# Reversed context and its turns placed among the opening's normalised quarters; the plain context turned last

## What was changed

- ScalarE reverses the first half of ctx between the second and third normalised quarter, instead of after the fourth. After the quarters it copies CRT's four quarters, then the first two of CT, makes lessb and the gates' tanh, and copies the last two of CT behind them.
- TensorE turns XN's and ctx's first two quarters, then CR's first two, then XN and CR in turn; the skip sums follow. Ctx's last two quarters are turned between the first and the second head of the convolution. CR's turns go to banks 6, 7, 0, 1 and the skip sums to banks 6, 7, 2, 3. A wait for all skip products stands ahead of the second head.
- VectorE makes hskip after the statistics, and each half of XN * CR as soon as its half is there: the first ahead of the reversal of the second half, the second between the last two VT copies.
- The warm-up products between the turns are two groups of two instead of three.
- The semaphore of the turns of ctx and CR is parted from that of XN.

```diff
@@ -44,6 +44,8 @@
 
 SYM = HALF * HEAD + HALF * HALF
 CBANK = (2, 3, 4, 5)
+
+RBANK, KBANK = (6, 7, 0, 1), (6, 7, 2, 3)
 
 SBANK = ((0, 1, 2, 3), (4, 6, 7, 5))
 DBANK = (2, 3, 0, 1)
@@ -234,6 +236,8 @@
         s_tp0 = sem("turned_in_psum0")
         s_tp = [s_tp0] + [sem(f"turned_in_psum{n}") for n in (1, 2, 3)]
         s_tv = [sem(f"turned{n}") for n in range(4)]
+        s_cps = sem("ctx_in_psum")
+        s_rps = sem("reversed_ctx_in_psum")
         s_ct = sem("ctx_turned")
         s_crt = sem("reversed_ctx_turned")
         s_vc = sem("v_times_ctx")
@@ -664,10 +668,13 @@
                 return XN[:, b, :].rearrange("c (t m) -> c t m", t=LT)
 
 
-            normed(0, lambda b: forward(b)[:, :, ::-1])
+            for q in range(2):
+                normed_quarter(0, lambda b: forward(b)[:, :, ::-1], q)
             act.wait_ge(s_in["ctx0"], 16)
             act.activation(CR[:, 0:4, :, :], CN[:, 0:4, :].rearrange("c b (t m) -> c b t m", t=LT)[:, :, :, ::-1],
                            ACT.Copy).then_inc(s_rev[0], 1)
+            for q in range(2, 4):
+                normed_quarter(0, lambda b: forward(b)[:, :, ::-1], q)
 
             def out_of_psum(n, dst, q, first, bnk, done):
 
@@ -696,15 +703,20 @@
                     logits(3)
 
 
+            def ctx_out(landed, dst, q, bnk, done):
+                act.wait_ge(landed, q + 1)
+                act.activation(turned_out(dst, q), turned_in(bnk), ACT.Copy).then_inc(done, 1)
+
             for q in range(4):
-                out_of_psum(0, CT, q, q + 1, 4 + q, s_ct)
-            for q in range(4):
-                out_of_psum(0, CRT, q, 8, q, s_crt)
+                ctx_out(s_rps, CRT, q, RBANK[q], s_crt)
+            for q in range(2):
+                ctx_out(s_cps, CT, q, 4 + q % 2, s_ct)
             act.wait_ge(s_in["cst"], 16)
             act.activation(lessb[:, :], K[:, K_LESS:K_LESS + P], ACT.Copy).then_inc(s_less, 1)
             act.wait_ge(s_in["small"], 32)
             act.activation(gt[:, :], gin[:, :], ACT.Tanh).then_inc(s_gates, 1)
-
+            for q in range(2, 4):
+                ctx_out(s_cps, CT, q, 4 + q % 2, s_ct)
             act.wait_ge(s_rev[1], 1)
             act.wait_ge(s_crt, 4)
             act.activation(CRTH.rearrange("p (n t b) c -> p n t (b c)", n=HALVES, t=LT),
@@ -987,27 +999,31 @@
             def v_out_of_psum(quarters):
                 for q in quarters:
 
-                    dve.wait_ge(s_tp[0], 2 * q + 1)
+                    dve.wait_ge(s_tp[0], q + 1)
                     dve.tensor_copy(turned_out(VT, q), turned_in(q)).then_inc(s_tv[0], 1)
 
 
             norm_stats(0, lambda q: dve.wait_ge(s_in["x" + str(q // 2)], 16))
+            dve.wait_ge(s_in["cst"], 16)
+            dve.wait_ge(s_in["small"], 32)
+            dve.tensor_scalar(hskip[:, :], K[:, K_HEAD:K_HEAD + P], skipc[:, 0:1], None, ALU.mult).then_inc(s_vc, 1)
             v_out_of_psum((0, 1))
+            CRf = CR.rearrange("c b t m -> c b (t m)")
+
+            def v_times_ctx(half):
+                b = slice(4 * half, 4 * half + 4)
+                dve.wait_ge(s_xn[0], 4 * half + 4)
+                dve.wait_ge(s_rev[half], 1)
+                dve.tensor_tensor(XS[:, b, :], XN[:, b, :], CRf[:, b, :], ALU.mult).then_inc(s_vc, 1)
+
+            v_times_ctx(0)
 
             dve.wait_ge(s_in["ctx1"], 16)
             dve.tensor_copy(CR[:, 4:8, :, :], CN[:, 4:8, :].rearrange("c b (t m) -> c b t m", t=LT)[:, :, :, ::-1]
                             ).then_inc(s_rev[1], 1)
-            v_out_of_psum((2, 3))
-
-            dve.wait_ge(s_xn[0], B)
-            CRf = CR.rearrange("c b t m -> c b (t m)")
-            for half in range(2):
-                b = slice(4 * half, 4 * half + 4)
-                dve.wait_ge(s_rev[half], 1)
-                dve.tensor_tensor(XS[:, b, :], XN[:, b, :], CRf[:, b, :], ALU.mult).then_inc(s_vc, 1)
-            dve.wait_ge(s_in["cst"], 16)
-            dve.wait_ge(s_in["small"], 32)
-            dve.tensor_scalar(hskip[:, :], K[:, K_HEAD:K_HEAD + P], skipc[:, 0:1], None, ALU.mult).then_inc(s_vc, 1)
+            v_out_of_psum((2,))
+            v_times_ctx(1)
+            v_out_of_psum((3,))
 
             dve.wait_ge(s_in["kp1"], 32)
             dve.tensor_tensor(kpt[:, PAD:PAD + 1], kpt[:, PAD:PAD + 1], dt1[:, :], ALU.add).then_inc(s_d1, 1)
@@ -1015,7 +1031,7 @@
             for q in range(4):
                 b = slice(2 * q, 2 * q + 2)
                 dve.wait_ge(s_skip, q + 1)
-                dve.tensor_tensor(XS[:, b, :], bank(4 + q).rearrange("c (b l) -> c b l", b=2), CRf[:, b, :],
+                dve.tensor_tensor(XS[:, b, :], bank(KBANK[q]).rearrange("c (b l) -> c b l", b=2), CRf[:, b, :],
                                   ALU.mult).then_inc(s_skc, 1)
 
             def combine(a, query):
@@ -1355,11 +1371,13 @@
 
         @block.tensor
         def _(pe):
-            def turn_quarter(n, src, q, bnk):
-
+            def turn_four(src, q, bnk):
                 for k in range(4):
                     last = pe.transpose(PS[:, bnk, P * k:P * k + P], src(2 * q + k // LT, k % LT), ident)
-                last.then_inc(s_tp[n], 1)
+                return last
+
+            def turn_quarter(n, src, q, bnk):
+                turn_four(src, q, bnk).then_inc(s_tp[n], 1)
 
             def keep_warm(bnk, count):
 
@@ -1377,17 +1395,41 @@
             pe.wait_ge(s_const, 1)
             keep_warm(0, WARM_START)
             pe.wait_ge(s_in["cst"], 16)
+            def turn_ctx(q):
+                pe.wait_ge(s_in["ctx" + str(q // 2)], 16)
+                if q >= 2:
+                    pe.wait_ge(s_ct, q - 1)
+                turn_four(half_of(CN), q, 4 + q % 2).then_inc(s_cps, 1)
+
+            def turn_reversed(q):
+                pe.wait_ge(s_rev[q // 2], 1)
+                if q >= 2:
+                    pe.wait_ge(s_tv[0], q - 1)
+                turn_four(lambda b, t: CR[:, b, t, :], q, RBANK[q]).then_inc(s_rps, 1)
+
+            def skip_sums(q):
+                pe.wait_ge(s_vc, 2 + q // 2)
+                if q < 2:
+                    pe.wait_ge(s_crt, q + 1)
+                else:
+                    pe.wait_ge(s_tv[0], q + 1)
+                pe.matmul(bank(KBANK[q]), hskip[:, :], XS[:, 2 * q:2 * q + 2, :].rearrange("c b l -> c (b l)"),
+                          start=True, stop=True).then_inc(s_skip, 1)
+
+            turn_normed(0, 0)
+            keep_warm(7, WARM_V)
+            turn_ctx(0)
+            turn_normed(0, 1)
+            turn_ctx(1)
+            keep_warm(7, WARM_V)
+            turn_reversed(0)
+            turn_reversed(1)
+            turn_normed(0, 2)
+            turn_reversed(2)
+            turn_normed(0, 3)
+            turn_reversed(3)
             for q in range(4):
-                turn_normed(0, q)
-                if q < 3:
-                    keep_warm(7, WARM_V)
-                pe.wait_ge(s_in["ctx" + str(q // 2)], 16)
-                turn_quarter(0, half_of(CN), q, 4 + q)
-            for q in range(4):
-                pe.wait_ge(s_rev[q // 2], 1)
-
-                pe.wait_ge(s_tv[0], q + 1)
-                turn_quarter(0, lambda b, t: CR[:, b, t, :], q, q)
+                skip_sums(q)
 
             def route(n, rw, rows, q, bnk):
                 pe.wait_ge(s_tv[2 * n + 1], q + 1)
@@ -1424,12 +1466,6 @@
                     turn_logits(q)
 
 
-            pe.wait_ge(s_vc, 3)
-            pe.wait_ge(s_ct, 4)
-            for q in range(4):
-                pe.matmul(bank(4 + q), hskip[:, :], XS[:, 2 * q:2 * q + 2, :].rearrange("c b l -> c (b l)"),
-                          start=True, stop=True).then_inc(s_skip, 1)
-
             def convolve_head(a, i, u):
                 h = GROUP * i + u
                 pe.wait_ge(s_T[a][u], 16 * (i + 1))
@@ -1445,7 +1481,11 @@
                 pe.matmul(bank(y + 1), far, early, start=False, stop=True).then_inc(s_conv[a], 1)
 
             def convolve():
-                for u in range(GROUP):
+                convolve_head(0, 0, 0)
+                for q in range(2, 4):
+                    turn_ctx(q)
+                pe.wait_ge(s_skc, 4)
+                for u in range(1, GROUP):
                     convolve_head(0, 0, u)
                 with pe.Fori(1, H // GROUP) as i:
                     for u in range(GROUP):
```

## What the kernel has to compute

```python
# x, ctx: (8, 128, 256); 16 heads of 8 channels
def _L0_xattn_ref(v, k, bias, x1, x2, num_heads):   # v = layernorm(x), x1 = x2 = ctx
    kv = vr[:, :, :, None, :] * x2r[:, :, None, :, :]        # 8x8 pairs in each head
    y = irfft(rfft(kv, n=2L) * rfft(k, n=2L))[..., :L]       # causal convolution over l
    y = y + kv * skip
    out = jnp.einsum('bhijl,bhil->bhjl', y, x1r)
x = x + jnp.tanh(g_xattn[0]) * _L0_xattn_ref(_layernorm(x), L0_xattn_k, fside_S2_0, ctx, ctx, 8)
x = x + jnp.tanh(g_ffn[0]) * ...     # mixture of experts, 8 experts
x = x + jnp.tanh(g_xattn[1]) * ...   # second convolution, with ctx as k and v
x = x + jnp.tanh(g_ffn[1]) * ...     # mixture of experts, 64 experts
```

## Baseline

| | us |
|---|---|
| median of 3 runs | 502.27 |
| lowest and highest | 502.26, 502.34 |
| the profiled execution's own time | 501.96 |
| its span in the trace | 500.1 |
| TensorE busy in the span | 468.7 (94%) |
| granted TensorE clock, mean | 0.982 |
| TensorE busy in 0 to 20 us | 15.07 |
| TensorE busy in 23 to 70 us | 46.74 of 47.00 |
| granted clock in 0 to 20 and in 23 to 70 us | 0.91, 1.00 |

### Its profile

One profiled execution on the slowest core, in us unless ns is written; L12 is line 12 of the kernel. 1 busy time (PEld: TensorE's weight loads), 2 busy tenths in 40 slices (PEclk: granted clock), 3 DMA queues, 4 the chain that ended last, 5 costly groups with the idle time before them and its releaser, 6 DMA issues.

```text
span 500.1 us, 7791 instructions
## 1 busy us (share of the span) xinstructions
PE 468.7 (94%) x1987; PEld 344.1 (69%) x1990; DVE 332.7 (67%) x500; ACT 227.0 (45%) x495; POOL 267.3 (53%) x300
## 2 busy tenths in 40 slices
PE   6999999989998886669999999998999999999995
PEld 3644454545567866458888888886788888888884
DVE  3679983322224698167998997667778677777773
ACT  3600006323333763654555554645564455555552
POOL 4487422760006996832655557635656555565650
PEclk9999999999999997988999999999999999999999
DMA  7299210212214551124655554433565555555441
GB/s 234 79 361 372 71 43 2 84 63 85 84 59 120 134 159 48 51 73 131 176 162 165 165 159 137 152 111 108 175 193 165 166 175 161 161 161 158 160 128 45
DMA packets 52258, 67.99 MB, mean 136 GB/s; under 512 B 7018, under 2 KB 32522, under 8 KB 52236
## 3 DMA queue, kind: packets, MB, share of 16 engines
q1 hardware_dynamic: 43264, 55.60, 37.4%
q10 hardware_dynamic: 8204, 10.03, 5.9%
q0 software_dynamic: 768, 2.10, 1.4%
HBM read 61.38 MB, written 6.32 MB: 135 GB/s over the span
## 4 chain that ended last, share of the span: by engine, by line
PE 74%; DVE 8%; issue 6%; POOL 4%; DMA 3%; ACT 3%; SPq 0%; DVEq 0%; ACTq 0%; POOLq 0%
PE PS L1671 16%; PE PS L1672 15%; PE PS L1673 15%; PE PS L1555 5%; DVE Y L1183 3%; PE PS L1573 3%; PE PS L1443 2%; PE PS L1445 2%; PE PS L1444 2%; DVE OT L1188 2%; PE PS L1361 2%; DMA CN<-ctx 2%; POOL WL L605 2%; PE PS L1399 1%; POOL xsort L548 1%
## 5 line engine op out<-in xcount | busy, mean ns | idle before, releaser
L605 POOL TENSOR_TENSOR WL<-WR,WH 128x256 fp32r<-128x256 f32 (+1 forms) x128 | 153.2, 1218 | 122.0 <-ACT WH L809 122.0
L1671 PE MATMUL PS<-XH,WH 128*128 128x512 f32 x256 | 102.1, 399 | 4.9 <-POOL WL L605 4.7
L1672 PE MATMUL PS<-XL,WH 128*128 128x512 f32 x256 | 100.7, 394 | 0.0
L1673 PE MATMUL PS<-XH,WL 128*128 128x512 f32 x256 | 100.7, 393 | 0.0
L1252 DVE TENSOR_TENSOR TK<-SI,WB 128x512 f32<-128x512 f32 x64 | 83.1, 1299 | 8.1 <-DMA WB<-wtok 1.7
L867 ACT ACTIVATE HI<-TK 128x512 fp32r<-128x512 f32 x64 | 40.5, 633 | 89.4 <-DVE TK L1252 89.4
L809 ACT ACTIVATE WH<-WR 128x256 fp32r<-128x256 f32 (+1 forms) x128 | 64.7, 520 | 15.1 <-PE PS L1673 15.0
L1256 DVE TENSOR_TENSOR LO<-TK,HI 128x512 fp32r<-128x512 f32 x64 | 45.3, 709 | 34.0 <-ACT HI L867 33.8
L1671 PEld LDWEIGHTS PS<-XH,WH 128*128 128x128 f32 x256 | 48.7, 190 | 16.6 <-POOL WL L605 6.0
L1673 PEld LDWEIGHTS PS<-XH,WL 128*128 128x128 f32 x256 | 48.8, 190 | 10.5
L1672 PEld LDWEIGHTS PS<-XL,WH 128*128 128x128 f32 x256 | 48.8, 191 | 9.8
(11 more groups left out here) (170 smaller groups left out, 712.1 us busy)
## 6 DMA issues: line engine op xcount, KB each, us to landing
WR<-w SPq DMA_DIRECT2D x64, 256.0 KB, 2.7
WB<-wtok SPq DMA_DIRECT2D x128, 128.0 KB, 2.9
WR<-w SPq DMA_DIRECT2D x64, 128.0 KB, 2.4
GU<-gu ACTq DMA_DIRECT2D x8, 512.0 KB, 7.1
TW<-kp1d SPq DMA_DIRECT2D x32, 128.0 KB, 3.0
TW<-kp SPq DMA_DIRECT2D x16, 128.0 KB, 5.9
DN<-dn ACTq DMA_DIRECT2D x8, 256.0 KB, 7.6
xsort<-zero ACTq DMA_DIRECT2D x1, 1920.0 KB, 9.9
```

The source lines that it names most:

```text
L605: pool.tensor_tensor(WL[:, u, w], WR[:, u, w], WH[:, u, w].bitcast(F32), ALU.subtract).then_inc(s_wl[part], 1)
L1671: pe.matmul(dst, high, xh, start=start, stop=False)
L1672: pe.matmul(dst, high, xl, start=False, stop=False)
L1673: return pe.matmul(dst, low, xh, start=False, stop=stop)
```

## Expected

TensorE's path to the convolutions was taken as the bound: first convolution 2.5 us earlier, 0.87 us given back for deferred turns, net 1.65 us at the second, carried without gaps to 500.6 us, range 500.0 to 502.2.

## Measured

About level: a run takes 0.46% less time than it did.

The kernel after is faster: 499.41 us in the median of 20 runs, against 501.91 us in 20 runs of the kernel before beside it. The ratio is 0.9954, with a 95% interval of 0.9939 to 0.9970, so about 2.3 us are gained (1.5 to 3.1); the two medians lie 2.50 us apart. The profiled execution took 498.16 us, its span is 496.4 us, and its mean granted clock is 0.993, where before it was 0.982, so the two traces are compared at the end of the heads, which both reached at full clock, and not at the end of the span.

The account below looks back on a forecast made before the run.

Parts of the forecast that it names:

- main mechanism: Opening: reversed context ready while ScalarE waits for the statistics, hskip and first product in VectorE's idle time; skip sums from 17.0 us.
- an earlier first convolution: TensorE's opening: the first convolution starts near 20.5 us instead of 23.0, 2.5 us earlier.
- 0.87 us given back behind it: Behind the first convolution: two deferred turns of the context give back 0.87 us of the earlier start.
- The times of the opening: Before the heads: skip sums 17.0 to 20.5 us, first convolution 20.5, skip products' end 22.0, CT whole 24.7.
- The gain at the second convolution: TensorE, second head: starts near 23.95 us instead of 25.6, net 1.65 us earlier.
- the last skip sum was to be held by VT's last copy: End of the skip sums: the last waits for VT's last copy, put at 18.35 us, and the sums end at 20.5.
- from the first convolution on, TensorE runs without a gap: Convolution heads: TensorE never idles, 2.58 us a head, so a shift of the start should carry to the end.
- its strongest danger: Zero store and weight loads some 7 us later bunch with Toeplitz loads; one late, some 3 us of stalls, 503.6 us.

## Looking back

### Why the prediction had the main mechanism right and the gain too small

The prediction was 500.6 us with a range of 500.0 to 502.2, a gain of 1.65 us on a base of 502.27; measured were 499.41 us and a gain of about 2.3 us (1.5 to 3.1) on a base of 501.91. What it added up, step by step, was an earlier first convolution, 0.87 us given back behind it for two deferred turns of the context, and then a stretch without gaps that carries the shift to the end. "End of the heads" below is the start of the four identity products behind the 16 heads, in one trace of each kernel.

**The main cause is that the products XN * CR (normed input with the reversed context) left TensorE's path.** In the kernel before, VectorE made both after its last copy, in 2.35 us, and TensorE stood 1.06 us before it could start the skip sums at 19.49 us. In the kernel after it starts them at 17.24 us and stands nowhere between the first turn of ctx and the end of the heads. With the two products alone put back behind the copies, TensorE stood 1.48 and 0.90 us again and the kernel took 501.3 us, within what the measurement can tell of the 501.97 us before (ratio 0.9979, 0.9950 to 1.0008). Its end of the heads came 3.15 us later than in the kernel after, but 1.75 us of that are a collision of VectorE's products with GpSimd's, which the kernel before did not have, so 3.15 us is not what the change took away.

**Two smaller parts of the change add to it.** The kernel after has one warm-up pair less, worth up to 0.43 us on TensorE; put back, it cost nothing in an execution where the clock was back near 12.8 us, and what it costs with the clock back near 14.5 us, as in the kernel after, was not measured. And the fifth head of the kernel before had a gap that the kernel after has not, worth 0.52 us at the end of the heads.

**It hangs on ScalarE's early reversal of the context.** With the reversal alone put back behind the four normalised quarters, the end of the heads came 1.51 us later, at 64.39 instead of 62.88 us, and the second head started no earlier than in the kernel before (25.77 against 25.60 us). With VectorE's new order alone in the old kernel, where the reversal is late and the turns of CR wait for VT's banks, the end of the heads came 2.48 us later than before. The forecast treated the parts as one schedule, and that was right: the one that was tried alone cost time.

**The times of the opening were forecast well.** The skip sums were put at 17.0 us and began at 17.24, the first convolution at 20.5 (20.73), the second at 23.95 (24.26), the skip products' end at 22.0 (21.82), and CT's completion at 24.7 (25.1). The gain at the second convolution was to be 1.65 and was 1.34 us; ctx's first half was used 0.20 us later in this execution. One reading was wrong and cost nothing: the last skip sum was to be held by VT's last copy, but by TensorE's rows it started near 19.8 us, and that copy had ended at 18.57.

**Turning ctx last gains nothing in itself,** as the forecast said when it gave 0.87 us back. With those turns ahead of the first head again, the time from the first turn of CR to the end of the heads was 48.24 us, against 48.26.

**The step that failed is "from the first convolution on, TensorE runs without a gap".** In the kernel before there was one, 0.42 us ahead of the fifth head, and with that head's slower first product 0.52 us in all. The profile put it down to GpSimd, whose product for that head was done near 29.8 us. It was the Toeplitz load of that head, asked for at 25.9 us and landed 7.6 us later, beside a 1920 KB store of zeros and the first expert weights. With the store alone moved behind the weights in the old kernel, the load landed in 4.6 us and the 0.52 us were gone. So the shift at the second convolution was not simply carried to the end: it grew from 1.34 to 1.87 us, where the forecast had 1.65 at both.

**The same step had the sign of a side effect wrong.** The forecast named the delay of the zero store and the weight loads by some 7 us as its strongest danger, with loads bunched and a time of 503.6 us. By the traces the store moved by 4.95 us, from 21.08 to 26.03, and the first expert load by 0.76, from 25.80 to 26.56. The Toeplitz load of the fifth head now came ahead of both and landed in 2.9 us. That gave about 0.5 us of the 1.87 us that the traces show at the end of the heads. It was a narrow matter: with VectorE's order alone changed and the store in its old place, the load landed in 6.8 us and there was no gap either.

**The failed step alone does not carry the time out of the range.** The forecast lies 1.19 us above the measured median, and the low end of the range 0.59 above it. Of the 1.19, 0.36 are the base (502.27 us in three runs, 501.91 in twenty), 0.2 the schedule (1.87 instead of 1.65, the gap's 0.53 less the 0.31 short at the second convolution), and some 0.6 neither.

**The range took no account of how far the clock moves one kernel.** The two profiled spans differ by 3.7 us, of which 1.87 are there at the end of the heads, 1.9 at 150 us and 2.2 at the first MAX8 of the second router. The last 1.5 us come between the first and the last MAX8 of that router, 113.8 us before and 112.3 after, with a mean granted clock of 0.97 and 1.00 in 210 to 325 us. That stretch took 112.3 us as well with the turns of ctx first, at the same mean clock of 0.993, and 114.0 with the products late, at 0.982, so it goes with the clock of the execution and not with the kernel. Runs of the kernel after at a mean clock of 0.993 took 497.5 to 498.3 us and at 0.978 took 501.4 to 501.6; of the kernel before, 500.1 (one run) and 503.4 to 504.6. Fitted together with one slope for the clock, the two kernels differ by 2.3 to 2.5 us (with and without two single runs of the kernel before), with a standard error of 0.24. That leaves 0.4 to 0.6 us over the 1.87, about twice that error, for which no run names a cause. Three runs of before within 0.1 us looked like a steady base, and one kernel in fact spreads over 4 us.

### What to carry to other kernels

Follow the few products that the waiting engine needs back to the first engine that could give its input earlier: here the gain of VectorE's early products was gone without ScalarE's early reversal, and VectorE's new order alone cost 2.48 us in the old kernel. A gap whose named releaser was done long before is to be checked against the landing times of loads, and a large store that nobody waits for is better issued where no small load is due. A point read in one trace is one execution: with the products put back late the end of the heads came 3.15 us later than in the kernel after, and ten runs were 2.5 us slower at equal clock. On TensorE, work put off inside a queue that never idles is only moved (48.24 against 48.26 us here).

### What the runs showed of the hardware

VectorE and GpSimd held each other up when both multiplied two tensors from SBUF: VectorE's 128x1024 products took 2.05 us each instead of 1.18, two GpSimd pair products 5.33 instead of 3.86, and a VectorE addition of 16 elements 1.89 instead of 0.14. VectorE's products with one operand in PSUM took 0.62 us each in the kernel after, and GpSimd's pair products beside them kept their 1.9 us. The Trainium skill, page "SBUF — State Buffer", section "Who interferes with whom", says that a tensor_tensor with both inputs in SBUF contends with GpSimd's reads; the trace with the products late agrees.

The low granted clock early in the kernel did not end at the same point of the program. Groups of four 128x128 turns took 1.06 us at 1.2 GHz and 0.60 at 2.4; the full clock came back near 12.8 us in the kernel with the third warm-up pair and near 14.5 us in the kernel after, whose TensorE queue is the same up to there. It had also fallen earlier in the first (mean granted clock 0.56 in 9 to 12 us, against 0.85); TensorE had stood 3.19 us there and then worked without a pause from 9.99 us on; in the kernel after it had stood 3.69 us, worked from 9.64, and paused 0.55 us ahead of the first turn of ctx at 11.26. That moved the turns of CR by 0.6 us, more than several of the steps weighed here.

A 512 KB load issued on ScalarE's queue behind the 1920 KB store held that queue for 3.42 us in the kernel after, where it had taken 0.38 us before with the same store 4.7 us older.
